# Output product at the beginning of a tile's slot, and slice-weight sums from ScalarE's copy

## The edit

On TensorE, VectorE and the DMA queue of SyncE, the output product of a tile, the adding of it and the loads for it move from the end or middle of the slot to its beginning: the product stands between the turning of the tile's normalised rows and the wait for the reduced tile, the adding right behind the reduction. TensorE's four products with a column of ones go away; ScalarE's one copy of the turned weights becomes four, each with an accumulated sum into `norm_part`, and VectorE adds these sums one slot later than before, behind the reduction. Some waits on `norm_used` that guarded the old place go with them.

```diff
--- before.py
+++ after.py
@@ -135,6 +135,7 @@
         head_max = sb("head_max", [P, H])
         head_neg = sb("head_neg", [P, H])
         norm_sum = sb("norm_sum", [P, 4])
+        norm_part = sb("norm_part", [P, 2, 4])
         head_sum = sb("head_sum", [P, H])
         head_rec = sb("head_rec", [P, H])
         expo = sb("expo", [P, DI])
@@ -246,7 +247,6 @@
         masked = sem("masked")
         bits_psum = sem("bits_psum")
         keys_ready = sem("keys_ready")
-        norm_psum = sem("norm_psum")
         norm_used = sem("norm_used")
         exp_ready = sem("exp_ready")
         sw_ready = sem("sw_ready")
@@ -453,6 +453,9 @@
                     sp.wait_ge(xn_free, n + 1)
                     sp.wait_ge(table_stored[s], 16 * (p + 2))
                     sp.dma_start(xn_t[:, s, :], tables[own][bass.ds((2 * i + s) * P, P), :]).then_inc(xn_landed[s], 16)
+                    ending = to_finish(n, p, s) if finish else []
+                    for m, slot, q in ending:
+                        load_to_finish(m, slot, q + 1)
                     if exists(n + 1):
 
                         sp.wait_ge(x_free, n + 1)
@@ -463,9 +466,6 @@
                         sp.wait_ge(normed_ready, 2 * q + slot - 1)
                         sp.dma_start(ln_x[:, slot, :], x_rows[bass.ds((2 * q + slot) * P, P), :]
                                      ).then_inc(lnx_landed[slot], 16)
-                    ending = to_finish(n, p, s) if finish else []
-                    for m, slot, q in ending:
-                        load_to_finish(m, slot, q + 1)
                     for slot, q in to_normalise(p, s, prepare):
 
                         row = (2 * i + s if prepare == 1 else 2 * (i + s) + slot) * P
@@ -658,7 +658,7 @@
             v.sem_inc(x_free, 1)
             v.sem_inc(swt_kept, 2)
             v.sem_inc(out_ready, 2)
-            v.sem_inc(norm_used, 1)
+            v.sem_inc(norm_used, 2)
             for s in range(2):
                 v.sem_inc(table_stored[s], 16)
 
@@ -746,9 +746,9 @@
                                 head_rec[:, :].unsqueeze(2).to_broadcast([P, H, G]), ALU.mult
                                 ).then_inc(sw_ready, 1)
 
-            def add_norm(m):
-                v.wait_ge(norm_psum, m + 1)
-                v.tensor_tensor(norm_sum[:, :], norm_sum[:, :], bank[6][:, 508:512], ALU.add).then_inc(norm_used, 1)
+            def add_norm(m, s):
+                v.wait_ge(swt_kept, m + 3)
+                v.tensor_tensor(norm_sum[:, :], norm_sum[:, :], norm_part[:, s, :], ALU.add).then_inc(norm_used, 1)
 
             def pair(b, i, prepare, finish, mixing):
                 p = b * PAIRS + i
@@ -763,8 +763,10 @@
                     v.drain()
                     v.tensor_scalar(agg_f[:, :], agg[:, :], floor[:, s:s + 1], None, ALU.max).then_inc(agg_ready, 1)
                     ending = to_finish(n, p, s) if finish else []
-                    for m, slot, q in ending[:-1]:
+                    for m, slot, q in ending:
                         finish_tile(m, slot, q)
+                    if exists(n - 2):
+                        add_norm(n - 2, s)
                     if mixing:
                         mix_steps(b, i, s, 0)
 
@@ -797,10 +799,6 @@
                     v.bn_aggr(mv2[:, :], stats2[:, :]).then_inc(ln2_var_ready, 1)
                     if exists(n + 4):
                         unpack_segments()
-                    for m, slot, q in ending[-1:]:
-                        finish_tile(m, slot, q)
-                    if exists(n - 1):
-                        add_norm(n - 1)
                     if mixing:
                         mix_steps(b, i, s, 2)
 
@@ -931,7 +929,9 @@
             over_batches(v, pair)
             head_maxima(TOTAL - 1)
             slice_weights(TOTAL - 1)
-            add_norm(TOTAL - 1)
+            add_norm(TOTAL - 2, 0)
+            v.drain()
+            add_norm(TOTAL - 1, 1)
             for at in sorted(steps):
                 for step in steps[at]:
                     step(B)
@@ -990,8 +990,13 @@
             def keep_turned(m, s, q):
 
                 act.wait_ge(swt_stored[s], 16 * (q + 1))
+                act.wait_ge(norm_used, m + 1)
                 act.wait_ge(swt_psum, m + 1)
-                nc.scalar.activation(swt_out[:, s, :], bank[3][:, :], ACT.Copy).then_inc(swt_kept, 1)
+                for k in range(4):
+                    cols = slice(k * P, (k + 1) * P)
+                    last = nc.scalar.activation(swt_out[:, s, cols], bank[3][:, cols], ACT.Copy,
+                                                accum_out=norm_part[:, s, k:k + 1])
+                last.then_inc(swt_kept, 1)
                 act.wait_ge(swt_kept, m + 3)
                 act.dma_start(turned[bass.ds(m * P, P), :], swt_out[:, s, :]).then_inc(swt_stored[s], 16)
 
@@ -1031,8 +1036,7 @@
                     act.wait_ge(xn2t_psum, n + 1)
                     nc.scalar.activation(xn2_t[:, :, :], bank[4][:, C:2 * C].rearrange("p (m c) -> p m c", m=2),
                                          ACT.Copy).then_inc(xn2t_ready, 1)
-                    if mixing and (2 * i + s, 2) in steps:
-                        act.wait_ge(norm_used, n + 1)
+                    if mixing:
                         mix_steps(b, i, s, 2)
 
             def copy_sums(done):
@@ -1106,7 +1110,6 @@
             over_batches(act, pair)
             exponentials(TOTAL - 1)
             keep_turned(TOTAL - 1, 1, TOTAL // 2 - 1)
-            act.wait_ge(norm_used, TOTAL + 1)
             for at in sorted(steps):
                 if keep_mix in steps[at]:
                     act.wait_ge(swcur_free, TOTAL - TILES + 2)
@@ -1153,11 +1156,6 @@
                 for k in range(4):
                     last = nc.tensor.transpose(bank[3][:, k * P:(k + 1) * P], sw[:, k * P:(k + 1) * P], ident[:, :])
                 last.then_inc(swt_psum, 1)
-                pe.wait_ge(norm_used, m + 1)
-                for k in range(4):
-                    last = mm(bank[6][:, 508 + k:509 + k], sw[:, k * P:(k + 1) * P], ones_col[:, :],
-                              start=True, stop=True)
-                last.then_inc(norm_psum, 1)
                 for k in range(2):
                     mm(bank[k][:, :], xn2[:, s, k * P:(k + 1) * P], sw[:, :], start=False, stop=False,
                        skip_group_check=True)
@@ -1197,12 +1195,11 @@
                                                    ident[:, :])
                     last.then_inc(xn_free, 1)
                     ending = to_finish(n, p, s) if finish else []
-                    for m, slot, q in ending[:-1]:
-                        pe.wait_ge(keys_ready, TOTAL)
+                    for m, slot, q in ending:
+                        pe.wait_ge(keys_ready, n + 4 if exists(n + 4) else TOTAL)
                         pe.wait_ge(out_ready, m + 2)
-                        finish_tile(m, slot, q + 1, b)
-                    if mixing and (2 * i + s, 0) in steps:
-                        pe.wait_ge(norm_used, n)
+                        finish_tile(m, slot, q + 1, b - 1 if mixing else b)
+                    if mixing:
                         mix_steps(b, i, s, 0)
                     pe.wait_ge(agg_ready, n + 1)
                     for k in range(2):
@@ -1214,13 +1211,11 @@
                         mm(bank[4][:, 0:C], h_t[:, k, :], wg[:, k, :], start=(k == 0), stop=False)
                     mm(bank[4][:, 0:C], ones[:, :], wg_b[:, :], start=False, stop=True).then_inc(gnn_psum, 1)
                     if finish:
-                        pe.wait_ge(out_ready, ending[-1][0] + 2)
+                        pe.wait_ge(out_ready, ending[-1][0] + 3)
                     if exists(n + 5):
                         pack_bits(n + 5)
                     else:
                         pe.wait_ge(keys_ready, TOTAL)
-                    for m, slot, q in ending[-1:]:
-                        finish_tile(m, slot, q + 1, b - 1 if mixing else b)
                     if mixing:
                         mix_steps(b, i, s, 1)
                     if exists(n - 1):
@@ -1235,8 +1230,7 @@
                     for k in range(2):
                         mm(bank[5][:, :], xn2_t[:, k, :], wlog[:, k, :], start=(k == 0), stop=False)
                     mm(bank[5][:, :], ones[:, :], blog[:, :], start=False, stop=True).then_inc(logits_psum, 1)
-                    if mixing and (2 * i + s, 2) in steps:
-                        pe.wait_ge(norm_used, n + 1)
+                    if mixing:
                         mix_steps(b, i, s, 2)
 
 
@@ -1361,7 +1355,6 @@
 
             over_batches(pe, pair)
             add_slices(TOTAL - 1, 1)
-            pe.wait_ge(norm_used, TOTAL + 1)
             for at in sorted(steps):
                 for step in steps[at]:
                     step(B)
```

## The computation

```python
# graph part: each row takes the maximum over its first 25 neighbours
h = concat([layernorm(x), max over the S=25 gathered rows of layernorm(x)])
x = x + relu(h @ W + b)
# mixer, on xn = layernorm(x)
sw = softmax((xm @ W_slice.T + b_slice) / temp)            # 8 heads x 64 slices a row
snorm = sw.sum(2)                                          # over the 2048 rows of a batch
st = einsum('bhnc,bhng->bhgc', fx, sw) / (snorm + 1e-05)
ot = _hydra(st)                                            # the small "mixing" network, once a batch
out = einsum('bhgc,bhng->bhnc', ot, sw)                    # the output product, with sw again
x = x + out @ out_w.T + out_b
```

## Where the time went without the edit

| | before |
|---|---|
| median of three timed runs | 4471.4 us (4461.69 to 4471.6) |
| span of the profiled execution | 4473.9 us |
| TensorE busy | 2972.3 us (66%) |
| VectorE busy | 3113.0 us (70%) |
| ScalarE busy | 1378.6 us (31%) |
| GpSimd busy | 3069.5 us (69%) |
| chain that ended last | TensorE 39%, VectorE 25%, GpSimd 9%, VectorE's queue 9%, ScalarE 8% |

### Profiler output for the unedited kernel

One profiled execution on the slowest core, in us unless ns is written; L12 is line 12 of the kernel. 1 busy time (PEld: TensorE's weight loads), 2 busy tenths in 40 slices (PEclk: granted clock), 3 DMA queues, 4 the chain that ended last, 5 costly groups with the idle time before them and its releaser, 6 DMA issues.

```text
span 4473.9 us, 40770 instructions
## 1 busy us (share of the span) xinstructions
PE 2972.3 (66%) x8816; PEld 1595.6 (36%) x8816; DVE 3113.0 (70%) x5765; ACT 1378.6 (31%) x4044; POOL 3069.5 (69%) x3252
## 2 busy tenths in 40 slices
PE   4656566766767667666666666667666667667668
PEld 1323233433334333333333333333333333334336
DVE  7676767867677767777777767776767776777743
ACT  2333323333333233233232333333323333223220
POOL 6777777677767776677766677666776667766740
PEclk9666666666767667676776766767677676677777
DMA  7555554455545555455554555545555455544542
GB/s 241 170 163 175 158 169 152 156 175 186 165 153 175 185 169 166 149 186 173 187 161 153 166 186 178 160 153 173 183 185 158 153 173 177 177 153 155 163 123 99
DMA packets 342744, 747.36 MB, mean 167 GB/s; under 512 B 73195, under 2 KB 189551, under 8 KB 326128
## 3 DMA queue, kind: packets, MB, share of 16 engines
q0 software_dynamic: 153600, 419.64, 31.4%
q1 hardware_dynamic: 170480, 291.64, 19.1%
q10 hardware_dynamic: 18432, 33.56, 2.0%
HBM read 660.67 MB, written 83.89 MB: 166 GB/s over the span
## 4 chain that ended last, share of the span: by engine, by line
PE 39%; DVE 25%; POOL 9%; DVEq 9%; ACT 8%; issue 5%; ACTq 2%; DMA 1%; SPq 0%; POOLq 0%
DVE sb_agg L761 20%; POOL sb_gathered L583 9%; PE bank L1214 9%; PE bank L1147 9%; PE bank L1135 7%; DVEq L763 7%; ACT sb_expo L986 6%; PE bank L1158 2%; PE bank L1215 2%; PE bank L1154 2%; PE bank L1138 2%; ACTq L979 2%; DVEq L737 2%; PE bank L1274 1%; PE bank L1290 1%
## 5 line engine op out<-in xcount | busy, mean ns | idle before, releaser
L583 POOL DMA_INDIRECT sb_gathered<-normed_table,sb_indices x3200 | 3057.7, 956 | 1246.3 <-issue 990.9
L761 DVE TENSOR_REDUCE sb_agg<-sb_gathered 128x256 f32<-128x6400 f32 x128 | 1402.2, 10955 | 7.2 <-DMA sb_gathered<-normed_table,sb_indices 7.2
L1214 PE MATMUL bank<-sb_gnn_w,sb_h_t 128*128 128x256 f32 x1024 | 476.2, 645 | 698.7 <-ACT sb_h_t L1021 698.7
L986 ACT ACTIVATE sb_expo<-bank,sb_head_neg 128x64 f32<-128x64 f32 x1024 | 305.9, 325 | 1246.3 <-DVE sb_head_neg L738 1246.3
L1214 PEld LDWEIGHTS bank<-sb_gnn_w,sb_h_t 128*128 128x128 f32 x1024 | 321.0, 329 | 816.2 <-ACT sb_h_t L1021 747.2
L1147 PE MATMUL bank<-sb_mask,sb_pack 128*128 128x256 bf16 x1024 | 483.4, 629 | 45.2 <-ACT sb_mask L980 44.0
L994 ACT ACTIVATE sb_swt_out<-bank 128x512 f32<-128x512 f32 x128 | 76.4, 597 | 1231.3 <-PE bank L1154 1231.3
L1209 PE MATMUL bank<-sb_ident,sb_agg_f 128*128 128x128 f32 x256 | 83.8, 428 | 550.6 <-DVE sb_agg_f L764 550.4
L732 DVE TENSOR_TENSOR sb_out_t<-sb_x_back,bank 128x256 f32<-128x256 f32 x112 | 47.1, 420 | 455.8 <-PE bank L1138 455.6
L1135 PE MATMUL bank<-sb_mix,sb_sw_cur 128*128 128x256 f32 x896 | 363.1, 579 | 0.9 <-DVE sb_out_t L732 0.6
L1162 PE MATMUL bank<-sb_sw,sb_xn 128*128 128x512 f32 x512 | 341.2, 802 | 0.0
(11 more groups left out here) (199 smaller groups left out, 3827.2 us busy)
## 6 DMA issues: line engine op xcount, KB each, us to landing
sb_adj_t<-in_adj SPq DMA_DIRECT2D x128, 1024.0 KB, 6.4
sb_gathered<-normed_table,sb_indices POOLq DMA_INDIRECT x3200
turned_weights<-sb_swt_out ACTq DMA_DIRECT2D x128, 256.0 KB, 6.5
sb_sw_cur<-turned_weights SPq DMA_DIRECT2D x112, 256.0 KB, 7.2
sb_x_t<-in_x SPq DMA_DIRECT2D x128, 128.0 KB, 6.6
sb_xn_t<-normed_table SPq DMA_DIRECT2D x128, 128.0 KB, 6.5
x_rows<-sb_x SPq DMA_DIRECT2D x128, 128.0 KB, 2.5
sb_ln_x<-in_x SPq DMA_DIRECT2D x112, 128.0 KB
```

What stands on the lines that cost most here:

```text
L583: pool.indirect_dma_start(out=gathered[:, s, k * C:(k + 1) * C], out_offset=None, in_=tables[own], in_offset=bass.IndirectOffsetOnAxis(ap= ...
L761: v.tensor_reduce(agg[:, :], gathered[:, s, :].rearrange("p (k c) -> p c k", k=S), AX_X, ALU.max).then_inc(gather_free, 1)
L986: last = nc.scalar.activation(expo[:, cols], bank[5][:, cols], ACT.Exp, bias=head_neg[:, h:h + 1], accum_out=head_sum[:, h:h + 1])
L1214: mm(bank[4][:, 0:C], h_t[:, k, :], wg[:, k, :], start=(k == 0), stop=False)
```

## Forecast, written ahead of the run

VectorE paced before; GpSimd's gathers, 3057.7 us busy plus 990.9 us issue gaps (4048.6 us), would pace after. Of GpSimd's 255.4 us of waits it took 243 us off 4471.4 us: 4228 us, range 4205 to 4290.

## Measured

The kernel now needs 5.1% less time.

| | before | after |
|---|---|---|
| median of the timed runs | 4466.95 us (4461.69 to 4471.6) | 4241.66 us (4230.06 to 4242.9) |
| span of the profiled execution | 4473.9 us | 4240.2 us |
| VectorE busy | 3113.0 us | 3106.9 us |
| TensorE busy | 2972.3 us | 2818.5 us |
| ScalarE busy | 1378.6 us | 1446.8 us |

The ratio is 0.9487, with a 95% interval of 0.9471 to 0.9503: 5.1% faster, 13.7 us above the predicted 4228 us and inside its range. (The kernel before ran again beside the changed one; its median there is 4466.95 us.)

The account below looks back on a forecast made before the run.

Parts of the forecast that it names:

- VectorE paced the tiles: Kernel before, above all a batch's ten mixing slots: VectorE paces and GpSimd waits behind it for free gather buffers.
- the gain is capped by GpSimd's 255.4 us of waits: GpSimd's waits for a free gather buffer: removing VectorE's 793.8 us brings at most 255.4 us, to 4216 us.
- both waits should go: End of each VectorE slot: waits for output product (455.8 us) and norm products (338.0 us), 6.2 us a tile, should vanish.
- The forecast of 25 to 31 us for a slot of VectorE: VectorE's slots shrink from about 30.5 us without mixing, more with it, to 25 to 31 us, and GpSimd paces.
- 243 us: Amount taken off 4471.4 us, below the 255.4 us bound because a few waits stay around the mixing chain: 4228 us.
- ScalarE has room for four copies: ScalarE's copy of the turned weights becomes four with an accumulator read each, on an engine with room.
- The rival, a late load of the slice weights that holds up TensorE: Load lands only in the new slot, TensorE's product delays the reduced tile's turning: about 4760 us; slower 0.04.
- The 2.6 us a slot that the rival assumed: Net time that the slice weights' load and copies would add to each of 112 slots, ending at about 4760 us.

## Review

### Why the prediction was right, and which of its steps missed

**The main cause.** Before, VectorE paced the tiles: at the end of each slot it stood still for TensorE's output product (455.8 us over the span) and for TensorE's sums of slice weights (338.0 us), and so freed the gather buffers late; GpSimd waited 255.4 us for them. The change took most of that: GpSimd's waits fell to 36.1 us, 219.3 of the 233.7 us between the two profiled spans. With one of 25 gathers left out the kernel before gained only 27 us, the changed kernel 117.8 us: GpSimd's gathers hardly paced before and pace now.

**That the gain is capped by GpSimd's 255.4 us of waits held.** 793.8 us of waits at the slot's end brought 225.3 us (4466.95 to 4241.66 us). In every kernel with 25 gathers GpSimd spent 3048 to 3058 us on them and 979 to 991 us in its issue gaps, however long VectorE waited. Of VectorE's two waits 128.6 us stayed; of the 665.2 us that went, 284.4 us came back as waiting for gathered rows (57.1 us before, 341.5 after) and 162.6 us as waiting for TensorE's mixing products inside the mixing slots, the first ten of a batch, which carry the mixing network of the batch before (60.3 us before, 222.9 after). The prediction named the first and not the second. The Trainium skill ("Perfetto Trace Analysis", Optimization Strategy) says to find the gaps on the engine one is optimizing, and the semaphore that ends each; this trace agrees, as the 255.4 us on GpSimd that VectorE ended gave nearly the whole gain. The Trainium skill ("Perfetto Trace Analysis", Identifying the Most-Contended Engine) picks the engine by occupancy, the time that it spends executing. By that VectorE (70% before, 73% after) stands ahead of GpSimd (69% and 72%), and the measurement says otherwise for the kernel after: with its issue gaps GpSimd fills 4036.8 of 4240.2 us, or 95% (4048.6 of 4473.9 us, 90%, before), and it is the one that paces.

**That both waits should go held for one.** The wait for the sums fell to 3.6 us. The wait for the product fell to 125.0 us, in 40 of 112 slots. Six of these waits, of 7.7 to 10.3 us, make 58.8 us: they lie in the sixth slot of a batch, where products of the mixing network stand on TensorE ahead of the output product, so that it ends some 10 us after the reduction. The others are shorter, up to 4.0 us, or up to 6.5 us in the kernel's last four slots, which finish two tiles or more each. The sixth slot of one batch (VectorE's timeline after):

```profile
2255.42 10.98 DVE L761 TENSOR_REDUCE sb_agg<-sb_gathered 128x256 f32<-128x6400 f32 x1
2277.11 0.42 DVE L732 TENSOR_TENSOR sb_out_t<-sb_x_back,bank 128x256 f32<-128x256 f32 x1 [10.26 <-PE bank L1141]
...
2303.62 11.04 DVE L761 TENSOR_REDUCE sb_agg<-sb_gathered 128x256 f32<-128x6400 f32 x1
```

From one reduction to the next it takes 48.2 us, where the same slot took 41.8 us before, and GpSimd waits 5.43 us behind it. The forecast of 25 to 31 us for a slot of VectorE's missed here, and in three more mixing slots of this batch, which took 35.7 to 37.1 us. Later slots catch up, for instance in 25.6 us (from 2423.10 to 2448.69 us), until the gathers pace again, some 31.8 us a tile (2572.74 to 2604.52 us).

**The size of the gain was somewhat overstated.** The prediction took 243 us off 4471.4 us. The gain was 225.3 us, 17.7 us less, from a time before of 4466.95 us, 4.5 us less; so 4241.66 us lies 13.7 us above the predicted 4228 us. The term that was too small is the waits that stay: 255.4 - 243 = 12.4 us were left for them, and 36.1 us stayed, 27.0 of these in five waits of 4.1 to 6.7 us behind the sixth slot just shown. The prediction put them at the mixing chain, which is where they are. GpSimd's busy time and gaps, taken as fixed, fell by 11.8 us and made good half of these 23.7 us. In the five kernels with 25 gathers the two together lie between 4027.5 and 4048.6 us without a pattern, so that part is luck.

**That ScalarE has room for four copies held.** It is busy 1446.8 us, 34% of the span, against 1378.6 us before.

**The rival, a late load of the slice weights that holds up TensorE, did not happen.** TensorE waited 5.5 us for that load over the whole span, at most 1.0 us at a time (us in total, times, longest us):

```profile
PE bank L1138 <- DMA sb_sw_cur<-turned_weights: 5.5, 10, 1.0
```

The 2.6 us a slot that the rival assumed had no row behind it. In the slots with no mixing, the last four of the kernel apart, the output product ended between 8.6 us ahead of the reduction's end and 2.3 us behind it. What the rival feared, that the product holds up the turning of the reduced tile behind it, did happen in the sixth slot of a batch, but behind the mixing products.

**What each part is worth.** The moved product alone gave 145.3 us (4321.3 us), the sums by ScalarE alone 170.5 us (4296.1 us), together 225.3 us. The smaller of the two waits was worth more. With the product moved alone the wait for the sums grew from 338.0 to 568.0 us, and the wait for the sums was longest in the mixing slots, in front of the reductions for which GpSimd was held up. TensorE's lighter load is a small part: with the products for the sums put back on it, unread, the changed kernel took 4257.0 us, 15.3 us more.

### What to carry to other kernels

In this kernel the worth of a removed wait was read from the engine that it held up, not from the wait: add up busy time and issue gaps of the engines that could pace, take the largest as the floor, and count, as a bound on the gain, only the waits that this engine suffers. Look also for the next wait of the engine that is set free: 162.6 us came back there, at the mixing products. Where two waits stand one behind the other at the end of a loop, removing one can let the pacing engine reach the other earlier, and the second grows (338.0 to 568.0 us here with the product moved alone). A loop's average says little where a few slots carry extra work: the waits inside those slots are the ones that count.

### What the runs showed of the hardware

The same products ran at different speeds in different places. Three stretches of the kernel before, one behind the other (us, busy us of PE, PEld, DVE, ACT, POOL with counts, then PEclk, the granted clock, DMA share, GB/s): the reduction, in which TensorE does next to nothing, the work behind it, and the output product at the slot's end.

```profile
2549.90:2561.20 11.30, 0.39 (x2) 0.15 (x2) 11.21 (x5) 0.00 (x0) 4.74 (x6) 0.53 0.40 133
2561.20:2575.00 13.80, 8.97 (x21) 4.52 (x22) 10.73 (x38) 8.04 (x24) 10.32 (x11) 0.62 0.40 113
2575.00:2579.00 4.00, 4.00 (x13) 2.73 (x12) 0.10 (x1) 0.00 (x0) 3.01 (x4) 0.65 0.36 105
```

The same columns in the kernel after, for the stretch ahead of the output product and for the product:

```profile
2499.50:2510.50 11.00, 9.56 (x24) 3.81 (x23) 3.08 (x8) 3.01 (x14) 8.28 (x9) 0.84 0.94 308
2510.50:2513.10 2.60, 2.60 (x12) 1.72 (x11) 2.60 (x1) 0.00 (x0) 1.97 (x3) 1.00 0.64 214
```

In its new place the product comes behind a stretch in which TensorE was busy 9.56 of 11.00 us, and runs at the full clock (1.00, 2.4 GHz); in its old place it came behind a nearly idle stretch and one in which TensorE was busy 8.97 of 13.80 us, and ran at 0.65 on average, a mix of 1.2 and 2.4 GHz. Over the whole span one of its matrix products took 579 ns on average before and 420 ns after:

```profile
L1135 PE MATMUL bank<-sb_mix,sb_sw_cur 128*128 128x256 f32 x896 | 363.1, 579 | 0.9 <-DVE sb_out_t L732 0.6
```

```profile
L1138 PE MATMUL bank<-sb_mix,sb_sw_cur 128*128 128x256 f32 x896 | 242.7, 420 | 37.6 <-issue 28.1
```

Where the product was moved alone, the work left behind at the slot's end ran slow instead, at 0.50 (1.2 GHz) for a whole stretch in which TensorE was busy 10.82 of 10.90 us, right behind a wait of 6.92 us; the sums in it took 1.70 us in place of 0.95:

```profile
2550.40:2561.30 10.90, 10.82 (x30) 6.46 (x31) 4.86 (x17) 4.36 (x5) 8.46 (x9) 0.50 0.58 166
```

The Trainium skill ("TensorE: Matmul & The Clock Gate", What's actually happening) says that the engine's default is the throttled clock and that activity releases it; the traces agree, with 0.53 in the idle stretch and 1.00 behind the busy one, but the stretch just shown, busy throughout, had not been granted the full clock yet. So a place in the order has a price of its own beside the waits.

ScalarE's copy of 128x512 took 0.60 us in one piece; in four pieces with an accumulated sum each it took about 1.1 us (from 2502.98 to 2504.12 us).
